# GpSimd's edge scatters and row gathers in a graph-network kernel: loops written out, index columns read in place, four scatters in flight

## The edit

Both loops of GpSimd are written out in full, with constants for the waits and addresses. The copies of the index column (and of a record's five words) into small buffers are gone, with their semaphore waits; the indirect DMAs read their indices, and the scatters their data, from `records` in place. Scatters rotate over four semaphores instead of two, so a scatter waits for the one four before it. The gathers keep eight buffers and the wait for the block that used the buffer before.

```diff
--- before.py
+++ after.py
@@ -521,13 +521,12 @@
         with ExitStack() as ctx:
             sb = allocate(ctx)
             ys = [sb(f"ys{s}", [NT, D]) for s in range(2)]
-            rcur = [sb(f"rcur{s}", [NT, 5]) for s in range(2)]
             cur = [sb(f"c_cur{s}", [EB, G, 4]) for s in range(2)]
             src = [sb(f"c_src{s}", [EB, G, N + R], F16) for s in range(2)]
             dst = [sb(f"c_dst{s}", [EB, G, NT], F16) for s in range(2)]
             deg, tmp = sb("deg", [NT, T]), sb("c_tmp", [NT, T])
             ld, hi, lo, mm, ev = (sem("rel_" + n) for n in ("loaded", "high", "low", "product", "taken"))
-            yst, sct, cp = sems("y_stored", 2), sems("scattered", 2), sem("record_copied")
+            yst, sct = sems("y_stored", 2), sems("scattered", 4)
             tl, ch, hot, cm, fl, sq = (sem("cnt_" + n) for n in ("table_loaded", "chain", "onehot", "product", "added", "sqrt"))
             block = ctx.enter_context(nc.Block())
             weights = rel_weights
@@ -557,8 +556,8 @@
                              lambda s: weights[bass.ds(p * 2 + s + 2, 1)].rearrange("a p k n -> (a p) k n"))
 
                 pairs(0, COUNT_FROM)
-                for s in range(2):
-                    sp.wait_ge(sct[s], 16 * (EC // 2))
+                for s in range(4):
+                    sp.wait_ge(sct[s], 16 * len(range(s, EC, 4)))
                 sp.dma_start(table[:, :, :], tab_rows).then_inc(tl, 16)
                 pairs(COUNT_FROM, PAIRS - 2)
                 pair(PAIRS - 2, lambda n: yv[(PAIRS - 2) * PT + n],
@@ -674,23 +673,11 @@
 
             @block.gpsimd
             def _(pool):
-                def scatter(c, s, first):
-                    if not first:
-                        pool.wait_ge(sct[s], c * 16)
-                    nc.gpsimd.tensor_copy(rcur[s][:, :].bitcast(U32),
-                                          rec[:, bass.ds(c * 2 + s, 1), :].rearrange("p a f -> p (a f)").bitcast(U32)).then_inc(cp, 1)
-                    pool.wait_ge(cp, c * 2 + s + 1)
-                    pool.nop(nofuse=True)
-                    pool.indirect_dma_start(out=tab, out_offset=bass.IndirectOffsetOnAxis(rcur[s][:, 4:5].bitcast(U32), 0),
-                                            in_=rcur[s][:, 0:4], in_offset=None).then_inc(sct[s], 16)
-
-                scatter(0, 0, True)
-                scatter(0, 1, True)
-                with pool.Fori(1, EC // 2) as c:
-                    scatter(c, 0, False)
-                    scatter(c, 1, False)
-                for s in range(2):
-                    pool.wait_ge(sct[s], 16 * (EC // 2))
+                for c in range(EC):
+                    if c >= 4:
+                        pool.wait_ge(sct[c % 4], 16 * (c // 4))
+                    pool.indirect_dma_start(out=tab, out_offset=bass.IndirectOffsetOnAxis(rec[:, c, 4:5].bitcast(U32), 0),
+                                            in_=rec[:, c, 0:4], in_offset=None).then_inc(sct[c % 4], 16)
 
     relation_block()
     xform.close()
@@ -705,7 +692,6 @@
             SL = 4 * G
             PIECES = 8
             yg = [sb(f"yg{s}", [EB, D]) for s in range(SL)]
-            row = [sb(f"row{s}", [EB, 1], U32) for s in range(SL)]
             cur = [sb(f"g_cur{s}", [EB, G, 4]) for s in range(4)]
             rel = sb("g_rel", [EB, NBP, R], F16)
             relt = [sb(f"g_relt{s}", [R, G, EB], F32R) for s in range(2)]
@@ -716,8 +702,8 @@
             iota32 = sb("iota32", [EB, NT])
             gl = sems("rows_gathered", SL)
             it = sem("gat_inverse_transposed")
-            cp, ld, ch, hot, ip, trn, rt, vv, sl, mm, fl = (sem("gat_" + n) for n in (
-                "row_copied", "loaded", "chain", "onehot", "inverse_parts", "transposed", "relation_rows", "weights",
+            ld, ch, hot, ip, trn, rt, vv, sl, mm, fl = (sem("gat_" + n) for n in (
+                "loaded", "chain", "onehot", "inverse_parts", "transposed", "relation_rows", "weights",
                 "selector", "product", "added"))
             block = ctx.enter_context(nc.Block())
 
@@ -731,21 +717,11 @@
 
             @block.gpsimd
             def _(pool):
-                def fetch(i, s, first):
-
-                    if not first:
-                        pool.wait_ge(mm, (i - 1) * (SL // G) + s // G + 1)
-                    nc.gpsimd.tensor_copy(row[s][:, :], table[:, bass.ds(i * SL + s, 1), 0:1].rearrange("p a f -> p (a f)").bitcast(U32)).then_inc(cp, 1)
-                    pool.wait_ge(cp, i * SL + s + 1)
-                    pool.nop(nofuse=True)
-                    pool.indirect_dma_start(out=yg[s][:, :], out_offset=None, in_=y,
-                                            in_offset=bass.IndirectOffsetOnAxis(row[s][:, :], 0)).then_inc(gl[s], 16)
-
-                for s in range(SL):
-                    fetch(0, s, True)
-                with pool.Fori(1, NB // SL) as i:
-                    for s in range(SL):
-                        fetch(i, s, False)
+                for b in range(NB):
+                    if b >= SL:
+                        pool.wait_ge(mm, (b - SL) // G + 1)
+                    pool.indirect_dma_start(out=yg[b % SL][:, :], out_offset=None, in_=y,
+                                            in_offset=bass.IndirectOffsetOnAxis(table[:, b, 0:1].bitcast(U32), 0)).then_inc(gl[b % SL], 16)
 
             @block.scalar
             def _(act):
```

## The computation

```python
seg = edge_type * n + dst
agg = jax.ops.segment_sum(x[src], seg, num_segments=N_REL * n)
cnt = jax.ops.segment_sum(ones, seg, num_segments=N_REL * n)
mean = agg.reshape(N_REL, n, -1) / jnp.maximum(cnt, 1.0).reshape(N_REL, n, 1)
h1 = jnp.einsum('rni,rio->no', mean, W_rel) + x @ W_root + b_rgcn
xw = h1 @ W_gcn
...
out = jax.ops.segment_sum(xw[src] * norm[:, None], dst, num_segments=n)
```

## Baseline

| | us |
|---|---|
| median of three runs | 4547.38 |
| span of the profiled execution | 4551.4 |
| TensorE busy (share of the span) | 3971.0 (87%) |
| GpSimd busy (share of the span) | 947.2 (21%) |
| first and last scatter of line 684 start | 88.7, 1203.0 |
| first block sums after 2800 us, and last of the stage, start | 2800.1, 3394.2 |
| TensorE busy from 1060 to 1180 us, from 1180 to 1280 us | 46.60 of 120, 67.36 of 100 |
| granted clock in the same two stretches | 0.71, 0.81 |

### Its profile

The page is one execution under the profiler, slowest core; times in us unless marked ns, Lnnn a source line. Parts: engine busy times, 40 slices in busy tenths (PEclk is TensorE's granted clock), DMA queues, the critical chain, the costliest instruction groups (busy, mean ns, idle before and its releaser), DMA issues. The chain is left out here.

```text
span 4551.4 us, 59127 instructions
## 1 busy us (share of the span) xinstructions
PE 3971.0 (87%) x21016; PEld 3531.5 (78%) x21016; DVE 1659.5 (36%) x3189; ACT 763.3 (17%) x1129; POOL 947.2 (21%) x1363
## 2 busy tenths in 40 slices
PE   3999999997399999999999969999989773889746
PEld 3999999997399999999999955454549663787635
DVE  6000000000245454545454214444443486314353
ACT  3111111111011111111111111111112110022201
POOL 1444444444300000000000025555540000000000
PEclk9999999998699999999999979999999885899967
DMA  3333333332122222222222236676751022111212
GB/s 96 101 87 103 103 102 101 86 103 86 25 89 77 93 73 92 75 93 74 93 73 95 78 110 190 197 202 198 202 173 42 3 72 80 56 39 43 58 43 92
DMA packets 147800, 432.09 MB, mean 95 GB/s; under 512 B 24274, under 2 KB 31561, under 8 KB 147679
## 3 DMA queue, kind: packets, MB, share of 16 engines
q1 hardware_dynamic: 109599, 294.27, 19.9%
q0 software_dynamic: 38080, 136.33, 11.4%
HBM read 275.17 MB, written 155.01 MB: 95 GB/s over the span
## 5 line engine op out<-in xcount | busy, mean ns | idle before, releaser
L142 PE MATMUL psum<-r_wh,ath 128*125 128x384 f32 x4320 | 1487.2, 344 | 3.5 <-PEq L646 3.5
L143 PE MATMUL psum<-r_wl,ath 128*125 128x384 f32 x4320 | 1459.5, 338 | 0.0
L145 PE MATMUL psum<-r_wh,atl 128*125 128x384 f32 x4320 | 1108.3, 338 | 0.0
L142 PEld LDWEIGHTS psum<-r_wh,ath 128*125 128x125 f32 x4320 | 802.4, 186 | 12.4 <-PEq L646 3.7
L143 PEld LDWEIGHTS psum<-r_wl,ath 128*125 128x125 f32 x4320 | 800.9, 185 | 0.1
L145 PEld LDWEIGHTS psum<-r_wh,atl 128*125 128x125 f32 x4320 | 780.3, 186 | 0.1
L578 ACT ACTIVATE ys<-psum 125x768 f32<-125x768 f32 x360 | 291.8, 811 | 1961.6 <-PE psum L145 1944.2
L788 PE MATMUL psum<-yg,g_sel 128*125 128x384 f32 x1376 | 524.2, 511 | 24.4 <-DMA yg<-scratch_y,row 19.8
L684 POOL DMA_INDIRECT scratch_table<-rcur x330 | 447.7, 1357 | 296.5 <-POOL rcur L680 275.2
L595 DVE TENSOR_TENSOR r_wl<-r_raw,r_wh 128x4608 fp32r<-128x4608 f32 x35 | 173.6, 4961 | 902.8 <-ACT r_wh L582 900.4
L618 DVE TENSOR_TENSOR count<-count,psum 125x1284 f32 x180 | 268.3, 1491 | 572.5 <-PE psum L654 572.5
(11 more groups left out here) (343 smaller groups left out, 3480.0 us busy)
## 6 DMA issues: line engine op xcount, KB each, us to landing
scratch_y<-ys SPq DMA_DIRECT2D x360, 375.0 KB
r_raw<-in_L_gnn_W_rel SPq DMA_DIRECT2D x34, 2304.0 KB, 11.8
room<-scratch_y SPq DMA_DIRECT2D x2, 3750.0 KB
yg<-scratch_y,row POOLq DMA_INDIRECT x344, 4.3
scratch_table<-rcur POOLq DMA_INDIRECT x330, 5.1
xs<-in_x SPq DMA_DIRECT2D x5, 750.0 KB
room<-in_x SPq DMA_DIRECT2D x10, 375.0 KB
scratch_x<-room SPq DMA_DIRECT2D x10, 375.0 KB
```

The source lines that it names most:

```text
L142: nc.tensor.matmul(o, lh, rh, start=start, stop=False)
L143: nc.tensor.matmul(o, lh, rl, start=False, stop=False)
L145: last = nc.tensor.matmul(o, ll, rh, start=False, stop=stop)
```

## Timing with the edit

New time over old: 0.9684, so faster.

| | before | after |
|---|---|---|
| median, us (four runs each) | 4546.68 | 4403.51 |
| lowest to highest, us | 4544.91 to 4547.55 | 4401.1 to 4408.39 |
| span of the profiled execution, us | 4551.4 | 4399.4 |
| GpSimd busy, us | 947.2 | 770.3 |

The ratio is 0.9684 (95% interval 0.967 to 0.9698): 143 us less by the medians, 152 us by the two profiled spans.

What follows compares the result with a forecast made beforehand. GpSimd was taken to bound both stages: its scatter loop delays the table, its gather pace holds TensorE's blocks. 4547 − 94 (table wait) − 53 (gathers) = 4400 us, range 4380 to 4430.

Steps and rivals of the forecast that it cites:

- The wait for the table: Relation stage: TensorE's 106.0 us wait for the table goes, except 12 us left by its load; 94 us gained.
- the step that failed: Scatters: 447.7 us of issue stays; copies (82.3), their waits (275.2) and most of 289.6 us of transfer waits go.
- The forecast end of that loop: Scatter loop ends near 550 to 650 us instead of 1204, well ahead of first count products near 1107 us.
- The gather stage: Without copy and wait GpSimd needs about 2.2 us per block; blocks hold 3.58 us instead of 3.9; 53 us gained.
- its rival: Gather stage: the gathers' transfers, not GpSimd's issue, hold blocks at 3.9 us; given little, same 0.03, slower 0.01.
- The strongest way to no gain: Scatter transfers served singly at 3.38 us, gather transfers holding blocks at 3.9 us: near 4547 us; same 0.03, slower 0.01.

## Review

### Why the prediction was right, and which step of it was not

The cause, outright: the change took away most of two waits of TensorE that GpSimd had set. The first, 106.0 us, was for a table that 330 scatters had to fill; 10.4 us of it is left. The scatters had been held by two in flight: with four in flight and the copies kept the last one started at 905.6 us, with the copies taken away as well at 666.5 us, instead of 1203.0 us, and the kernel's time was the same in both cases. The second, 55 us spread over the gather stage, was for rows whose issue a copy and the wait for it had stretched to 1.94 us each. The kernel took 4403.51 us, with 4400 forecast and 4546.68 before.

- **The wait for the table: right in its size.** 94 us were forecast, 106 less 12 that the table's own load would leave. The trace shows 95.6 us, with 10.4 us left. That rest was put down to the load's place behind a weight load: in the trace of the changed kernel the 724 KB table takes 12.5 us to land behind a 2304 KB weight load of 11.1 us, the two at some 415 GB/s together, and 5.1 us before the change, where no weight load was under way. With the table loaded one weight pair earlier it took 12.5 us again, but the wait was gone and the kernel took 4392.98 us, 10.5 us less. The Trainium skill, page "DMA: Bandwidth & Descriptors", section "Queues, rings and completion order", says that on each DMA engine the descriptors of one issuer's queue are consumed in ring order; the trace agrees, since a table a third of the weights' size lands no sooner than they do.

- **Why the scatter loop got short: the step that failed.** The prediction took the loop's time apart as issue, copies, waits for copies and waits for transfers, and struck out the last three together, the transfers' but for a rest, as if each fell by its own row, to end at 550 to 650 us. The end was near, 666.5 us, but the rows do not fall one by one. With the copies gone and two in flight the last scatter still started at 1126.8 us: 76 us of the 537 us, since the time of the copies had been hiding transfers, and the waits for transfers rose from 289.6 to 532.7 us. With the copies kept and four in flight it started at 905.6 us, well ahead of the table's load, which SyncE issues at 1103.8 us in the changed kernel, and the kernel took 4406.14 us, the same as with the whole change. So four in flight is enough for this half. Taking the copies away is not needed beside it, and without it brings most of the half but not all: at two in flight the kernel took 4430.78 us, 27.3 us more than with the whole change, where the half is worth 91.0 us.

- **The forecast end of that loop: too early, at no cost.** Besides 447.7 us of issue the range left 14 to 114 us from the first scatter at 88.7 us to the end. Measured were 427.5 us of issue, 71.9 us of waits for transfers that four in flight leave, and 80.1 us of gaps of 0.30 us at most issues, for which the forecast named no term. Last scatters at 666.5 and at 905.6 us gave the same time, so the forecast of 4400 us did not hang on this step; that the miss was harmless is this kernel's slack and no merit of the step.

- **The gather stage: right.** 53 us were forecast, from 3.58 us per block where rows were prefetched and 3.9 us elsewhere. The same matmuls of the steady part took 659 us and now take 604 us at 3.58 us per block. That GpSimd's pace and not the transfers held it was the forecast's claim against its rival, and it holds: with only the copy and its wait put back the kernel took 4456.19 us, with the whole old gather loop 4457.89 us. The two are 1.7 us apart and their ranges overlap, so writing the loop out was not worth anything that these runs show; the transfers had room, since the stage now moves 216 GB/s instead of 198.

- **The strongest way to no gain: half of it exists.** It was that four scatters in flight are served one at a time at the old pace, 3.38 us each, and that the gathers' transfers hold the blocks. Transfers that hold the scatters to nearly the old pace do occur, but at two in flight (3.15 us per scatter), not at four (1.75 us), and in the steady part of the gather stage TensorE waits for no gather.

- **What stays open.** The stages' gains add up to 151 us by the traces, 152 us by the two profiled spans, and 143 us by the medians; by times alone the scatters' half is 91.0 us and not 95.6. The profiled execution of the changed kernel was the fastest of its four and that of the kernel before lay above all of its timed runs; the few us are not explained further. The new gather loop was not run with the old scatters, and four in flight not in a loop that is not written out.

### What to carry to other kernels

When a loop alternates between work of its own and waits for transfers issued some turns back, its rows cannot be struck out one by one: taking work away turns into waiting until more transfers are in flight. Ask then which of two paces, issue or landing time over the number in flight, is the longer after the change. By the medians of these traces it is landing at two in flight, 5.3 / 2 = 2.65 us, where 3.15 us were measured, and issue with its gap at four, 1.49 us against 4.5 / 4 = 1.1 us, where 1.75 us were measured; so such an estimate picks the longer one rightly here but comes out low. Single scatters landed up to 11.8 and 10.2 us after their issue; how much of the rest that explains was not taken apart. Ask also what time the loop really has to meet: here it was the issue of the table's load at 1103.8 us, and last scatters at 666.5 and 905.6 us gave the same time. Where an engine feeds indices to an indirect transfer, reading them in place saved the 0.19 us copy and most of the 0.78 us behind it. That was worth 53 us where TensorE waited for GpSimd's pace, and nothing for scatters that four in flight already ended early enough.

### What the runs showed of the hardware that was not expected

Most of a copy's cost is not in its row. A copy of 128 index words took 0.19 us, but the gather that waits for it (a wait and a `nop` stand between) started 0.78 us after its end, in a loop and written out alike; without a copy the next gather started 0.30 us after the one before. So a gather every 1.94 us became one every 1.25 us, 0.69 us less, of which the copy's row shows 0.19. For scatters of 125 records it was 0.20 and 0.87 us, against 0.30 us.

An indirect transfer's issue is held where it meets certain work of VectorE. In the changed kernel a scatter's issue took 1.19 us at the median, but 4.70 us where it met VectorE's subtraction of two SBUF operands, and a gather's 0.95 us became 14.26 us beside eight comparisons on SBUF operands that ran for 13.44 us. All nine scatter issues of over 1.5 us (4.56 to 5.87 us) overlap one of the nine such subtractions that VectorE made while scatters were issued. The timelines of GpSimd and of VectorE around the first of these:

```profile
101.21 1.19 POOL L679 DMA_INDIRECT scratch_table<-records  x1 [0.30 <-issue]
102.70 4.70 POOL L679 DMA_INDIRECT scratch_table<-records  x1 [0.30 <-issue]
107.70 1.18 POOL L679 DMA_INDIRECT scratch_table<-records  x1 [0.30 <-issue]
```

```profile
101.38 4.96 DVE L594 TENSOR_TENSOR r_wl<-r_raw,r_wh 128x4608 fp32r<-128x4608 f32 x1 [7.28 <-ACT r_wh L581]
```

The scatter issued at 102.70 us ends 1.06 us after VectorE's instruction does (106.34 us), nearly its whole ordinary length later. The Trainium skill, page "SBUF — State Buffer", section "Who interferes with whom", says that a VectorE instruction with two inputs in SBUF contends with a GpSimd instruction that reads SBUF; the trace agrees for an indirect DMA whose indices lie there. No cost to the kernel shows here: the scatters end early, and soon after the one long gather TensorE waits 24.36 us for something else, VectorE's selectors behind the load of the bias.
